# Node stages run as pipelines over 13 steps; a node keeps its partition in both sums that hold it

### What does this kernel compute?

```python
def layer0(x, src, tgt, ef):            # MLP messages
    m = relu(concat[x[src], x[tgt], ef] @ W1 + b1) @ W2 + b2
    agg = segment_sum(m, tgt) / clip(counts(tgt), 1)
    u = relu(concat[x, agg] @ U1 + c1) @ U2 + c2
    return layernorm(x + u) * gamma + beta
def layer1(x, src, dst):                # attention with an own loop added to every node
    h = x @ W;  e = leaky_relu(a_s[src] + a_d[dst])          # 8 heads of 16 in the kernel's tables
    alpha = exp(e - segment_max(e)) / segment_sum(exp(...))
    out = segment_sum(h[src] * alpha) + gat_bias + x @ skip_W + skip_b
    return layernorm(out) * ln_g + ln_b
def layer2(x, src, dst): ...            # attention, values x @ W_val, no inner norm
def layer3(x, src, dst):                # attention, then batch norm over the nodes
    h = batchnorm(segment_sum(...) + bias);  return x + relu(h)
for layer in (layer0, layer1, layer2, layer3):
    x = _layernorm(x + layer(x, ...))
```

### Which lines change?

The sums of a node now lie in one partition in both windows that hold it: the target is taken modulo 128 (a bitwise and with 127), so an odd window has its halves exchanged, and the halves are added by VectorE in place, with no shift matrices. In the edge stages the factor of a chunk's first target is spread by one small matmul in place of two, and both windows are scaled with the same 128 x 16 factors. The node loops are unrolled into slots: in one slot the engines work on different steps (the means of step t+2, the update and norms of step t, the turning of step t-1, the table of step t-3), with two or three buffers for each tile. Old rows come back from memory (the input rows in layer 0, rows that the stage before has stored in layers 1 and 2), and GpSimd adds the row constants to them; the matmuls with the identity and with a row of ones are gone, and so are the copies of `xT`. For the own loop of layer 1 the node's own table row is loaded too, and its scores and weights are worked out for many steps at once, in two parts. Blocks past the last node (49 blocks hold nodes) are left out, so the thirteenth step has one block. The batch norm's and the final norm's loops are unrolled with two or three buffers as well. The diff, cut to its core (the old node loops stand in the kernel above; the loops over slots of the other engines call their functions in the same way):

```diff
-        rows = [dram("rows0", (NP, P))] + [dram(f"rows{l}", (NP, SW)) for l in (1, 2, 3)]
+        rows = [dram("rows0", (NP, P))] + [dram(f"rows{l}", (NBLK * P, SW)) for l in (1, 2, 3)]
...
         G = sb("G", [P, 2, K, SW])
         msg = sb("msg", [P, 2, K, SW])
-        memb = sb("memb", [P, 2, 64 + K * P])
...
-        ps_fac = ps[:, 6, 3 * P:3 * P + 4 * H]
+        ps_fac = ps[:, 6, 3 * P:3 * P + 2 * H]
...
+        SLOTS = range(-3, NS + 4)
+        PART = 4
+        def at(t, late):
+            return t - late if 0 <= t - late < NS else None
+        def cols_of(s):
+            return slice(s * BLK, s * BLK + QN[s] * P)
+        def even(s, a, b):
+            return acc[:, 8 * s + 1:8 * s + 2 * QN[s]:2, a:b]
+        def odd_low(s, a, b):
+            return acc[0:64, 8 * s:8 * s + 2 * QN[s] - 1:2, a:b]
+        def odd_high(s, a, b):
+            return acc[64:P, 8 * s + 2:8 * s + 2 * QN[s] + 1:2, a:b]
...
+            def load_rows(l, s):
+                g = NS * l + s
+                n, r = QN[s], g % 3
+                if l < 2 and s >= 3:
+                    sp.wait_ge(n_xb, g - 2)
+                    sp.wait_ge(n_base, g - 2)
+                if l == 2:
+                    if s >= 3:
+                        sp.wait_ge(n_read, s - 2)
+                d = slice(s * BLK, s * BLK + n * P)
+                sp.dma_start(rowsof(s_x[:, r, 0:n * P]),
+                             xrows[l][d, :].rearrange("(q p) c -> p q c", p=P)).then_inc(x_in[r], 16)
+                if l == 1:
+                    sp.dma_start(own_rows[:, r, 0:n, :],
+                                 rows[1][d, 0:MW].rearrange("(q p) c -> p q c", p=P)).then_inc(own_in[r], 16)
...
+            def addends(l, s):
+                g = NS * l + s
+                n, x = QN[s], g % 3
+                base, xb = rowsof(s_base[:, g % 2, 0:n * P]), rowsof(s_xb[:, x, 0:n * P])
+                xr = rowsof(s_x[:, x, 0:n * P])
+                def rep(k):
+                    return reps[:, k, :].unsqueeze(1).to_broadcast([P, n, P])
+                pool.wait_ge(x_in[x], 16 * (ring_uses(g, 3) + 1))
+                if s >= 2:
+                    pool.wait_ge(n_var[0], g - 1)
+                if l == 0:
+                    nc.gpsimd.tensor_tensor(base, xr, rep(2), ALU.add).then_inc(n_base, 1)
+                else:
+                    pool.wait_ge(own_in[x], 16 * (len([k for k in range(NS, g) if k % 3 == x]) + 1))
+                    pool.wait_ge(n_sel, 1 if s < PART else 2)
+                    then(nc.gpsimd.tensor_tensor(
+                        s_base[:, g % 2, 0:n * P].rearrange("p (q h f) -> p q h f", q=n, h=H),
+                        own_rows[:, x, 0:n, :].rearrange("p q (h f) -> p q h f", h=H)[:, :, :, 0:F],
+                        shares(0, s).unsqueeze(3).to_broadcast([P, n, H, F]), ALU.mult))
+                    nc.gpsimd.tensor_tensor(base, base, rep(3), ALU.add).then_inc(n_base, 1)
+                if s >= 3:
+                    pool.wait_ge(n_var[1], g - 2)
+                nc.gpsimd.tensor_tensor(xb, xr, rep(4 + l), ALU.add).then_inc(n_xb, 1)
...
-                for w in range(2):
-                    last = mm(ps_fac[:, 2 * w * H:2 * (w + 1) * H], memb[0:1, b, 64 * w:64 * w + P],
-                              factor[0:1, 2 * H:4 * H], start=True, stop=True)
-                last.then_inc(fac_out, 1)
+                mm(ps_fac, memb[0:1, b, 0:P], factor[0:1, 2 * H:4 * H], start=True, stop=True).then_inc(fac_out, 1)
...
-            def window_sums(s, width, signal):
-                for q in range(Q):
-                    w = (s * Q + q) * 2
-                    o = n_sum[:, q, 0:width]
-                    for k, m in enumerate((half_up, ident, half_down)):
-                        last = mm(o, m[:, :], acc[:, bass.ds(w + k, 1), 0:width].rearrange("p o n -> p (o n)"),
-                                  start=k == 0, stop=k == 2)
-                last.then_inc(signal, 1)
+            def turn_means(s):
+                pe.wait_ge(n_agg, s + 1)
+                if s:
+                    pe.wait_ge(n_aggT_in, s)
+                for q in range(QN[s]):
+                    last = nc.tensor.transpose(n_aggT[:, q * P:(q + 1) * P], acc[:, 2 * (Q * s + q) + 1, 0:P], ident[:, :])
+                last.then_inc(n_aggT_out, 1)
+            def hidden_products(s):
+                d = cols_of(s)
+                n = QN[s] * P
+                if s:
+                    pe.wait_ge(n_hid_in, s)
+                mm(n_hidden[:, 0:n], u1[:, 0, :], xT[:, d], start=True, stop=False)
+                if s == 0:
+                    pe.wait_ge(n_some_row, 32)
+                mm(n_hidden[:, 0:n], b2_u1[0:1, :], some_row[0:1, d], start=False, stop=False)
+                pe.wait_ge(n_aggT_in, s + 1)
+                mm(n_hidden[:, 0:n], w2u[:, :], s_agg[:, s % 2, 0:n], start=False, stop=True).then_inc(n_hid_out, 1)
+            def update(l, s):
+                g = NS * l + s
+                if l == 0:
+                    pe.wait_ge(n_hid_in, s + 1)
+                if s:
+                    pe.wait_ge(n_var[0], g)
+                for q in range(QN[s]):
+                    f = slice(q * P, (q + 1) * P)
+                    if l == 0:
+                        last = mm(n_update[:, f], s_hid[:, s % 2, f], u2[:, :], start=True, stop=True)
+                    else:
+                        last = mm(n_update[:, f], xT[:, s * BLK + q * P:s * BLK + (q + 1) * P], wsk[:, :],
+                                  start=True, stop=True)
+                last.then_inc(n_upd, 1)
+            def turn_rows(l, s):
+                g = NS * l + s
+                pe.wait_ge(n_xnew, g + 1)
+                if s:
+                    pe.wait_ge(n_kept, g)
+                for q in range(QN[s]):
+                    f = slice(q * P, (q + 1) * P)
+                    last = nc.tensor.transpose(n_turned[:, f], s_new[:, g % 3, f], ident[:, :])
+                last.then_inc(n_newT, 1)
+            def table_products(l, s):
+                g = NS * l + s
+                pe.wait_ge(n_kept, g + 1)
+                if s:
+                    pe.wait_ge(n_tab_in, g)
+                for q in range(QN[s]):
+                    n = s * BLK + q * P
+                    last = mm(n_tab[q // 2][:, (q % 2) * RW:(q % 2 + 1) * RW], xT[:, n:n + P], wext[:, l, :],
+                              start=True, stop=True)
+                last.then_inc(n_tab_out, 1)
...
+            def inner(l, s):
+                g = NS * l + s
+                act.wait_ge(n_shift[0], g + 1)
+                if s >= 2:
+                    act.wait_ge(n_var[1], g - 1)
+                normalise(s_y[:, g % 2, :], s_r[:, g % 2, :], 0, g % 2, QN[s], n_y)
+            def outer(l, s):
+                g = NS * l + s
+                act.wait_ge(n_shift[1], g + 1)
+                if s >= 3:
+                    act.wait_ge(n_newT, g - 2)
+                if g >= 3 and l < 2:
+                    act.wait_ge(xnew_stored[g % 3], 16 * ring_uses(g, 3))
+                normalise(s_new[:, g % 3, :], s_t[:, g % 2, :], 1, g % 2, QN[s], n_xnew)
+            def keep_rows(l, s):
+                g = NS * l + s
+                act.wait_ge(n_newT, g + 1)
+                copy(xT[:, cols_of(s)], n_turned[:, 0:QN[s] * P]).then_inc(n_kept, 1)
...
             dve.wait_ge(first_loaded, 16 * 4)
             link(ts(jtab[0:1, :].rearrange("p (c g) -> p c g", c=CH),
                     t_dst[0:1, :].rearrange("p (c k) -> p c k", c=CH)[:, :, 0:K:2], 6, None, ALU.arith_shift_right))
-            groups = jtab[0:1, :].rearrange("p (c g) -> p c g", c=CH)
-            bases = t_base.rearrange("p (c k) -> p c k", c=CH)
-            ts(bases[:, :, 0:K:2], groups, 64.0, None, ALU.mult)
-            link(ts(bases[:, :, 1:K:2], groups[:, :, 0:GR - 1], 64.0, None, ALU.mult))
+            link(ts(t_dst, t_dst, P - 1, None, ALU.bitwise_and))
             link(nc.vector.tensor_copy(rel[:, :], t_dst))
...
-                f = fspread[:, :].rearrange("p (w n) -> p w n", w=2)
                 two = acc[:, bass.ds(win[0], 2), :]
                 dve.wait_ge(added[GR - 1], past(l, c - 1))
                 if l == 1:
-                    tt(two[:, :, MW:SW], two[:, :, MW:SW], f[:, :, H:2 * H], ALU.mult)
+                    tt(two[:, :, MW:SW], two[:, :, MW:SW], fspread[:, H:2 * H].unsqueeze(1).to_broadcast([P, 2, H]), ALU.mult)
                 a = two[:, :, 0:MW].rearrange("p w (h c) -> p w h c", h=H)
-                tt(a, a, f[:, :, 0:H].unsqueeze(3).to_broadcast([P, 2, H, FW]), ALU.mult).then_inc(fac_used, 1)
+                tt(a, a, fspread[:, 0:H].unsqueeze(1).unsqueeze(3).to_broadcast([P, 2, H, FW]), ALU.mult).then_inc(fac_used, 1)
...
-            def steps(n, body):
-                start = count[0]
-                with dve.Fori(0, NS) as s:
-                    made = [0]
...
                 then(o)
-                dve.sem_inc(norm_paced, 1)
-                for q in range(Q):
...
+            def both_halves(s, a, b):
```

(169 more changed lines are left out.)

646 lines of the change are left out of this document (342 added, 304 removed).

### What does the profiler show before the change?

How to read it: one execution, slowest core, us unless ns; L and a number is a source line. 1 busy time by engine, 2 the same in 40 slices (tenths; PEclk the granted TensorE clock), 3 DMA queues, 4 the chain that set the end, 5 groups by cost and what they waited for, 6 DMA issues and landing times.

```text
span 9984.4 us, 147624 instructions
## 1 busy us (share of the span) xinstructions
PE 7617.1 (76%) x44592; PEld 6370.8 (64%) x44593; DVE 4982.3 (50%) x12729; ACT 2153.3 (22%) x7282; POOL 6220.2 (62%) x6545
## 2 busy tenths in 40 slices
PE   7999999986677777777655777777775777777774
PEld 5777777764466666666544666666664666666664
DVE  3333333331156666666422666666662566666664
ACT  1222222221122222222111222222221222222222
POOL 4777777650067777777401777777770677777772
PEclk8999898885578888888755888888886788888887
DMA  3333332220022222222100222222220222222221
GB/s 95 80 79 78 76 76 74 73 57 6 7 61 66 66 66 65 66 66 66 40 7 13 69 69 69 69 69 69 69 69 17 64 69 69 69 69 70 69 69 28
DMA packets 408173, 606.93 MB, mean 61 GB/s; under 512 B 209519, under 2 KB 288338, under 8 KB 408014
## 3 DMA queue, kind: packets, MB, share of 16 engines
q0 software_dynamic: 206336, 462.61, 19.1%
q1 hardware_dynamic: 201806, 143.95, 5.7%
HBM read 584.63 MB, written 20.80 MB: 61 GB/s over the span
## 4 chain that ended last, share of the span: by engine, by line
PE 39%; POOL 21%; issue 19%; DVE 15%; DVEq 4%; ACT 1%; DMA 1%; SPq 1%; POOLq 0%; ACTq 0%
POOL G L469 20%; PE ps L566 11%; PE ps L588 6%; PE ps L583 6%; PE ps L613 5%; DVE msg L1110 4%; DVEq L990 3%; DVE acc L1017 2%; PE ps L556 2%; PE ps L668 1%; PE ps L634 1%; DVE acc L1007 1%; DVE shared L1064 1%; DVE shared L1072 1%; PE ps L721 1%
## 5 line engine op out<-in xcount | busy, mean ns | idle before, releaser
L469 POOL DMA_INDIRECT G<-rows,idx x6448 | 6137.7, 952 | 2241.1 <-issue 1902.8
L566 PE MATMUL ps<-msg,memb 128*128 128x136 f32 (+2 forms) x12896 | 1812.0, 303 | 104.4 <-DVE msg L1110 104.1
L937 DVE TENSOR_TENSOR memb<-rel,ps 128x1664 f32<-128x1664 f32 x496 | 936.2, 1888 | 1885.8 <-PE ps L566 1885.6
L566 PEld LDWEIGHTS ps<-msg,memb 128*128 128x128 f32 x12896 | 1734.3, 210 | 134.9 <-issue 70.6
L613 PE MATMUL ps<-membT,shared 128*104 128x128 f32 x9672 | 1616.4, 334 | 2.2 <-ACT membT L760 2.2
L556 PE MATMUL ps<-ident,memb 128*128 128x128 f32 x6448 | 1117.3, 317 | 485.3 <-DVE memb L937 441.3
L613 PEld LDWEIGHTS ps<-membT,shared 128*104 128x104 f32 x9672 | 1465.1, 218 | 29.2 <-issue 3.3
L556 PEld LDWEIGHTS ps<-ident,memb 128*128 128x128 f32 x6448 | 813.3, 159 | 703.9 <-issue 386.7
L1017 DVE TENSOR_TENSOR acc<-acc,ps 128x136 f32 (+2 forms) x3472 | 1023.5, 295 | 433.8 <-DVE acc L1017 352.6
L760 ACT ACTIVATE membT<-ps 128x512 f32<-128x512 f32 x1984 | 953.0, 504 | 76.6 <-PE ps L556 65.3
L475 POOL TENSOR_TENSOR rstd<-varn,minus_half 128x4 f32<-128x4 f32 x78 | 78.6, 1008 | 1420.7 <-DVE varn L1153 1420.7
(11 more groups left out here) (205 smaller groups left out, 6048.7 us busy)
## 6 DMA issues: line engine op xcount, KB each, us to landing
G<-rows,idx POOLq DMA_INDIRECT x6448
shared<-marks_all SPq DMA_DIRECT2D x372, 156.0 KB
shared<-in_edge_attr SPq DMA_DIRECT2D x124, 256.0 KB
shared<-in_edge_attr SPq DMA_DIRECT2D x124, 160.0 KB
rows<-msg SPq DMA_DIRECT2D x39, 288.0 KB, 2.4
idx<-in_src SPq DMA_DIRECT2D x496, 6.5 KB
shared<-joins_all SPq DMA_DIRECT2D x372, 1.7 KB
rows<-msg SPq DMA_DIRECT2D x13, 256.0 KB, 2.9
```

Source lines behind the costliest of these rows:

```text
L469: nc.gpsimd.indirect_dma_start(G[:, b, t, 0:rows[l].shape[1]], None, rows[l], bass.IndirectOffsetOnAxis(idx[:, b, t:t + 1], 0)).then_inc(g ...
L566: last = mm(ps_sum[k // 2][:, 0:width], memb[:, b, 64 + k * P:64 + (k + 1) * P], msg[:, b, k, 0:width], start=k % 2 == 0, stop=k % 2 == 1 ...
L937: tt(memb[:, b, 64:64 + K * P].rearrange("p (k n) -> p k n", k=K), r, w, ALU.is_equal).then_inc(memb_ready, 1)
```

### How fast was the old version?

| | |
|---|---|
| median of three executions | 9952.7 us (9949.32 to 9965.64) |
| profiled execution, its own time | 9986.09 us |
| its span | 9984.4 us |
| PE busy | 7617.1 us (76%) |
| POOL (GpSimd) busy | 6220.2 us (62%) |
| DVE (VectorE) busy | 4982.3 us (50%) |
| ACT (ScalarE) busy | 2153.3 us (22%) |

### What was predicted before the run?

The prediction took chains of handovers between engines, not memory or one engine, to bound the node stages. Savings of 850 us there and 50 us in the edge stages summed to 900 us, giving 9050 us, range 8910 to 9210.

### Did it help?

Change in run time: -10.4%.

| | before | changed |
|---|---|---|
| median | 9959.17 us (9949.32 to 10003.9, 4 runs) | 8927.53 us (8913.7 to 8942.51, 4 runs) |
| ratio, 95% interval | | 0.8957 (0.8924 to 0.8989) |
| span of the profiled execution | 9984.4 us | 8911.7 us |

From the page of the changed kernel, two lines: engine totals, and the gather (page columns: count, then busy and mean ns, then idle before and its releaser).

A forecast was written before the change was run, and what follows sets the result against it.

The forecast's parts named there:

- What bounds the node parts before: Node stages: neither memory nor one engine; a step is a chain of handovers, 43, 38 and 20 us over 13 steps.
- The main cause: Node parts: steps overlap and matmuls leave PE, so a step costs its busiest engine's need; together 850 us saved.
- The lengths of before: Node stages before the change taken as about 560, 490 and 255 us, the last two loops as 175 us.
- The slots: Overlapped node steps: 13 us a slot in the first stage (DVE about 10, PE 16), 11 us DVE bound in the second.
- filling and emptying: Node stages: time added to the slots, giving 205 us for the first stage and about 200 us for the second.
- The parts after: Node parts after the change: 205, about 200 and 115 us for the three stages, 110 us for the last loops.
- The factor's matmul: Edge stages: two records of 0.258 us leave each of 372 chunks, 192 us of PE, 50 us taken as gain.
- The other side: Node stages: GpSimd's additions and row reloads take 40 us or more a slot, about 10000 us; same 0.01, slower 0.01.

### Why the prediction came out right, and which terms were off

The prediction gave 9050 us with a range of 8910 to 9210 and the kernel took 8928 us: inside, 18 us from the fast end, since 1032 us were saved where 900 were forecast. The node parts alone saved 182 us more than forecast; a gain of 50 us forecast for the edge stages, which did not come, took part of that error back. That is luck.

**What bounds the node parts before: right.** It said that a step there was a chain of handovers with no engine near full. The trace showed PE busy 63% and DVE 15% of the first stage's 580 us, which is 45 us for each of its 13 steps, and VectorE alone waited 264 us of it for the update's product.

**The main cause: shorter steps and their overlap, in the node parts. Right.** From the last addition of a layer to the next layer's first gather (and from there to the end for the last) the kernel spent 580, 559, 242 and 171 us before and 153, 177, 104 and 86 us after: 1032 of the 1073 us by which the profiled spans differ. With the new steps of the changed kernel run one after the other, everything else left alone, the parts took 362, 272, 164 and 157 us and the kernel 9345.9 us. So the shorter chain of a step (no shift, identity or ones matmuls, fewer copies, the own loop's scores worked out for many steps at once, a thirteenth step of one block; none of these was priced singly) saved 597 us by itself, and overlap 435 us on top. These shares depend on the order in which they are taken: with the overlap kept and PE's records per step brought back to nearly the old number, the kernel took 8996.9 us, and the three stages together only 92 us more. The lighter PE load may well be worth more than that behind the overlap, since the repeated matmuls brought PE's busy time in the first stage to 176 us, where it had been 366 us.

**The lengths of before: two terms read too short.** The sum used 490 us for the second stage and 560 for the first, from windows laid by eye on the page's slices. The starts of the last addition and the first gather give 559 and 580 us. The other two parts were taken 17 us too long. So the parts before sum to 1552 us and not to 1480, which is 72 of the 182 us by which their saving, forecast at 850 us, was undersized.

**The slots: set by the busiest engine, as forecast, but by another one in the first stage.** The forecast took 13 us a slot there, between DVE's 10 us and PE's 16 us at the low clock, and 11 us in the second stage, bound by DVE. Measured were 10.4 us, with DVE and not PE as the bound, and 12.0 us, with DVE. PE was busy 7.5 us in a slot (14.57 us in 20 us). The 16 us were too many even at the low clock: they count eight table records of 0.50 us as 4.0 us a step, where nine steps before the change show 24.9 us of busy time, 2.8 us each, since the records overlap. With the new steps run one after the other at a granted clock of 0.55 PE was busy 141 us in this stage, 11.5 us for each four blocks of the 49; overlapped, at a mean of 0.78, the same work kept it busy 100 us, 8.2 us each. DVE's forecast of 10 us met the 10.4 us partly by luck, since 2 us of the slot were delay by GpSimd that the sum did not hold (below): without it the slot was 8.4 us. In the second stage the slot was longer than forecast and the stage still 23 us shorter (177 against 200 us), because the forecast gave 57 us to filling and emptying (200 less 13 slots of 11): measured were 150 us from the first step's update to the last one's, and 27 us around them. The parts after were forecast at 630 us together and came to 520: the other 110 us.

**The factor's matmul: wrong.** The forecast put 50 us on the path, out of 192 us of PE time that were to leave the edge stages of layers 1 to 3, because PE was hardly idle before the message sums. Both the amount and the path were off. The 192 us are 744 records times 0.258 us; the records overlap, and the busy time of the factor's matmul fell from 232.9 to 160.1 us, by 73 us. All of PE's busy time in the three stages fell by 11 us only (4678 to 4667): in layer 1's it even rose, from 1595 to 1607 us with 242 records fewer, while the granted clock there was 0.80 in place of 0.84. And with the second factor matmul put back, the three stages grew by 2.1 us, within a spread of 21 us over four kernels with the same code there. What the forecast passed over is GpSimd. The windows of the edge stages of layers 1 and 2, before and then after the change, and GpSimd's waits in the two stages of before:

```profile
2772.30:4912.20 2139.90, 1594.79 (x10038) 1402.59 (x10036) 1307.41 (x3471) 507.83 (x1984) 1541.53 (x1612) 0.84 0.27 65
...
5471.10:7523.90 2052.80, 1533.88 (x9914) 1333.05 (x9912) 1261.23 (x3224) 458.08 (x1858) 1538.41 (x1612) 0.85 0.28 68
```

```profile
2313.00:4447.10 2134.10, 1606.86 (x9796) 1412.75 (x9796) 1308.91 (x3473) 491.59 (x1980) 1533.56 (x1612) 0.80 0.27 65
4623.80:6669.70 2045.90, 1533.63 (x9672) 1328.44 (x9672) 1262.85 (x3225) 456.91 (x1859) 1531.51 (x1612) 0.83 0.28 68
```

```profile
POOL G L469 <- issue: 454.1, 1490, 0.3
POOL G L469 <- DVE msg L1110: 118.9, 121, 2.2
```

```profile
POOL G L469 <- issue: 487.0, 1598, 0.3
```

In layer 2's stage the gathers took 1538 us, and GpSimd lost 487 us between them in gaps of 0.3 us that end for no wait the profile shows: 99% of the 2053 us, and as much in layer 3's. In layer 1's it was 93%, with 119 us more of waiting for VectorE to be done with the rows gathered earlier. So in layers 2 and 3 a chunk of 13 gathers had, by this reading, no room to become shorter by PE's freed time. That the gathers bound these stages is read from the traces and was not tried in a run. In layer 0's stage, where no factor is used, PE was busy 2067 of 2136 us (97%), so there it is PE that has little room.

**The edge stages' 44 us.** Layer 0's was 35 us shorter in the profiled execution after the change, and those of layers 1 to 3 together 9 us. Nothing of layer 0's chunks was changed but where the sums lie. Five kernels with the same code there took 2094 to 2122 us. In the last 930 us of this PE-bound stage of 2136 us the granted clock before was 0.88 and 0.89, against 0.92 and 0.94 after. Whether the change has a part in that stays open: one trace of before is too few, and by the medians, which differ by the 1032 us of the node parts, there is no gain left to explain.

**The other side** was told as GpSimd's additions and the reloads of rows taking 40 us a slot. In the first stage the two additions took 1.26 and 1.79 us, and GpSimd waited for rows once (19.4 us, before its first addition) and not again in either of the first two stages; but the additions did hold DVE up. With them cut to 8 columns, the slots of the first two stages fell from 10.4 to 8.4 and from 12.0 to 9.3 us, the two stages by 40 us together, and the kernel took 8866.3 us. The price was real, and about fifteen to twenty times smaller than that case needed.

The Trainium skill, "SBUF — State Buffer", section "SBUF: two separate sides", says that VectorE and GpSimd share one port pair, that an operation of VectorE with two SBUF inputs contends for it with one of GpSimd that reads SBUF, and that the one that starts later waits for the whole of the other. The trace agrees: VectorE's shift of 4 columns, which took 0.16 us elsewhere, began 0.06 us after GpSimd's addition of 1.26 us, took 1.22 us and ended 0.02 us after it.

### What carries over to other kernels?

Where the busiest engine of a loop is busy less than two thirds of the time, as PE was in the three node stages here (63%, 54% and 49%), look at how long a chain its steps form before counting any engine's work: here the shorter chain gained 597 us by itself and overlap 435 us behind it, and PE's extra records, once the steps overlapped, cost 92 us, so price each of the two with the other in place. Take stage lengths from the first and last start of an instruction that marks them, not from slices, and price an engine's work by the busy time of its group and not by its records times their mean, which counted 192 us where 73 us were busy. PE's granted clock changed here as well: it was 0.56 in the first stage before and 0.84 in the slots after. Before counting freed time of one engine as a gain, add the busy time and the gaps between instructions of every other engine in the same stage, stage by stage: one of them may fill it already, as GpSimd seems to do in two stages here, with 99% of each.

### What did the runs show of the hardware?

GpSimd and VectorE held each other up where both added from SBUF. In the changed kernel a 64 x 512 addition of VectorE that met GpSimd's took 1.66 us in place of 0.67, the shift of 4 columns took 1.22 us in place of 0.16, and GpSimd's own addition 1.79 us where the same instruction took 1.26 us in the kernel that ran one step at a time. VectorE's additions with one input in PSUM that ran beside GpSimd's power operation (0.85 us for the two of 304 columns that make the table rows) were not stretched; beside GpSimd's additions none of them ran in the slots looked at.

The same 373 matmul records of the first node stage had a mean granted clock of 0.55 when the steps ran one after the other in 362 us (PE busy 39% of it), and 0.78 in 153 us (PE busy 65%); with 1059 records in 234 us (75%) it was 0.87. In the second stage the records went from 245 to 931, PE's busy time from 60 to 127 us and the clock from 0.57 to 0.84, and the stage grew by 1.6 us of 177: PE had been idle for two thirds of it. In layer 1's edge stage it was 0.84 with PE busy 1595 of 2140 us before, and 0.80 with 1607 of 2134 us after.

Matmul records overlap in time: the factor's 1488 records with a mean of 266 ns were busy 232.9 us together, 0.16 us each, and the update's repeated records of 303 ns added 0.11 us each.
